# Level scores of both sequences in two row groups, one masked copy per level, products behind the projection, x and z units in turn

### What does this kernel compute?

```python
xn = layernorm(x)                                  # x: 32 x 512 x 256
xz = einsum('bld,ed->ble', xn, W_in)               # 1024 outputs: x_in and z, 512 each
x_in, z = split(xz, 2, axis=-1)
xc = silu(causal_conv4(x_in, conv_w) + conv_b)
Bm, Cm, dt = split(einsum('bld,ed->ble', xc, W_x)) # 64, 64, 1 (softplus on dt)
h  = exp(A * dt_t) * h + x_t[:, None] * (B_t * dt_t)   # scan over 512 tokens
y_t = einsum('bds,bs->bd', h, C_t)
y  = (y + xc * D) * silu(z)
out = x + einsum('bld,od->blo', y, W_out) + (xn @ expert_w[argmax(xn @ gate_w + gate_b)] + expert_b)
```

### What does the change do?

Each level has one group of scores, in which the matmuls of the two sequences alternate between the partitions 0 to 63 and 64 to 127 and between two PSUM banks; the two banks no longer alternate by level, so a level waits for the copy of the one before. One masked copy per level moves both sequences. Units are x, z, x, z; a level's scores come after each of the first seven x units, and all `cross` groups and first-sequence products after the sixteenth unit, and on ScalarE their copies too.

```diff
--- before.py
+++ after.py
@@ -36,7 +36,8 @@
 STAGE = STAGE_B + STAGE_C
 B_LOGIT, B_BC, B_CT, B_LGT, B_BT, B_EXP, B_RANK = 0, 2, 5, 6, 7, 8, 20
 C_TRA, C_XA, C_XB, C_TRB = 21, 25, 27, 29
-LEV = 2 * LEVELS
+LEV = LEVELS
+SLOT = 2
 YOUT = 2 * CD + 4
 SOFTPLUS = 14
 ROUTE = 10
@@ -44,8 +45,7 @@
 TILE_RING = 8
 
 
-UNITS = [(0, 0, 0), (0, 0, 1), (0, 1, 1), (0, 1, 0), (0, 2, 0), (0, 2, 1), (0, 3, 1), (0, 3, 0),
-         (1, 0, 0), (1, 0, 1), (1, 1, 1), (1, 1, 0), (1, 2, 0), (1, 2, 1), (1, 3, 0), (1, 3, 1)]
+UNITS = [(ab, c, z) for ab in range(2) for c in range(CD) for z in range(2)]
 LAG = 2
 X_UNIT = [UNITS.index((v // CD, v % CD, 0)) for v in range(2 * CD)]
 OF_KIND = [sum(1 for w in UNITS[:u + 1] if w[2] == UNITS[u][2]) for u in range(4 * CD)]
@@ -207,7 +207,9 @@
         a_neg = sb("a_neg", [P, DS])
         gb = sb("gb", [E, 1])
 
-        proj_bank, stage_bank, level_bank, yout_bank = (banks(n) for n in ("proj", "stage", "level", "yout"))
+        proj_bank, stage_bank, yout_bank = (banks(n) for n in ("proj", "stage", "yout"))
+        level_two = ctx.enter_context(nc.psum_tensor("level", [P, 2, 512], F32))
+        level_bank = [level_two[:, ab, :] for ab in range(2)]
 
         code = rows[:, 0:QB * E].rearrange("p (k e) -> p k e", e=E)
         reset = rows[:, 64:128]
@@ -371,7 +373,6 @@
                 return proj_bank[k % 2]
 
             stage = Use(stage_bank, stage_full, stage_copied)
-            level = Use(level_bank, level_full, level_done)
             yout = Use(yout_bank, yout_full, yout_done)
 
             def turn_x(m, ab, k):
@@ -461,14 +462,15 @@
                     ins = pe.transpose(ps[:, c * P:(c + 1) * P], blk(xc[n.par], ab, j)[:, c, :], ident[:, :])
                 ins.then_inc(stage_full, 1)
 
-            def score(n, ab, l):
+            def scores(n, l):
 
                 after(pe, kq_ready, n.count(LEVELS, l + 1))
-                ps = level.begin(n, LEV, ab * LEVELS + l)
+                after(pe, level_done, n.count(LEV, l))
                 for j in range(KB):
-                    kq = fac[ab * DS:(ab + 1) * DS, l, j * P:(j + 1) * P]
-                    right = kq.rearrange("p (g t h) -> p g t h", t=2, h=1 << l)[:, :, 1, :]
-                    ins = pe.matmul(ps[:, j * P // 2:(j + 1) * P // 2], kq, right, start=True, stop=True)
+                    for ab in range(2):
+                        kq = fac[ab * DS:(ab + 1) * DS, l, j * P:(j + 1) * P]
+                        right = kq.rearrange("p (g t h) -> p g t h", t=2, h=1 << l)[:, :, 1, :]
+                        ins = pe.matmul(level_bank[ab][:, j * P:j * P + P // 2], kq, right, start=True, stop=True)
                 ins.then_inc(level_full, 1)
 
             def cross(n, ab):
@@ -487,7 +489,7 @@
 
             def product_y(n, ab, c):
                 if c == 0:
-                    after(pe, level_done, n.count(LEV, (ab + 1) * LEVELS))
+                    after(pe, level_done, n.count(LEV, LEVELS))
                     after(pe, stage_copied, n.count(STAGE, (C_TRB if ab else C_XB)  + (KB if ab else 0)))
                 ps = yout.begin(n, YOUT, ab * CD + c)
                 for j in range(KB):
@@ -521,20 +523,15 @@
                         turn_xc(n, 0, j)
                 if do_ab:
                     turn_x(m, 1, 0), turn_x(m, 1, 1)
-                for u in range(8):
-                    if do_cd and u < LEVELS:
-                        score(n, 0, u)
+                for u in range(16):
                     if do_ab:
                         project(m, u)
+                    if do_cd and u % SLOT == 0 and u // SLOT < LEVELS:
+                        scores(n, u // SLOT)
                 if do_cd:
                     cross(n, 0), cross(n, 1)
-                for u in range(8):
-                    if do_ab:
-                        project(m, 8 + u)
-                    if do_cd and u < LEVELS:
-                        score(n, 1, u)
-                    if do_cd and u % 2:
-                        product_y(n, 0, u // 2)
+                    for c in range(CD):
+                        product_y(n, 0, c)
                 if do_cd:
                     for j in range(KB):
                         turn_xc(n, 1, j)
@@ -663,20 +660,14 @@
                         staged(n, C_TRA + j, xct[:, j, :], bank(n, C_TRA + j)[:, :])
                 if do_ab:
                     high_part(m, 2), high_part(m, 3)
-                    units(m, range(8))
-                if do_cd:
-                    cross_copy(n, 0), cross_copy(n, 1)
-                if do_ab:
-                    units(m, range(8, 11))
-                for c in range(CD):
-                    if do_cd and c < CD - 1:
-                        gated_high(n, 0, c)
-                    if do_ab:
-                        units(m, range(11 + 2 * c, min(13 + 2 * c, 16)))
-                if do_ab:
+                    units(m, range(16))
                     for v in range(2 * CD):
                         if X_UNIT[v] > 15 - LAG:
                             silu_x(m, v)
+                if do_cd:
+                    cross_copy(n, 0), cross_copy(n, 1)
+                    for c in range(CD - 1):
+                        gated_high(n, 0, c)
                 if do_cd:
                     for j in range(KB):
                         staged(n, C_TRB + j, xct[:, j, :], bank(n, C_TRB + j)[:, :])
@@ -788,6 +779,7 @@
             def clear_gm(n, ab):
 
                 if ab == 0:
+                    dve.wait_ge(wout_split, 2)
                     after(dve, diag_ready, n.count(1, 1))
                 after(dve, yout_full, n.plus(-1).count(YOUT, (ab + 1) * CD))
                 for j in range(KB):
@@ -795,21 +787,20 @@
                                             None, ALU.mult)
                 ins.then_inc(gm_cleared, 1)
 
-            def mask_level(n, ab, l):
-                u = ab * LEVELS + l
-                after(dve, level_full, n.count(LEV, u + 1))
+            def mask_level(n, l):
+                after(dve, level_full, n.count(LEV, l + 1))
                 if l:
-                    after(dve, level_done, n.count(LEV, u))
+                    after(dve, level_done, n.count(LEV, l))
                 else:
-                    after(dve, gm_cleared, n.count(2, ab + 1))
+                    after(dve, gm_cleared, n.count(2, 2))
                 dve.wait_ge(large_ready, 1)
                 pass_waits(dve, dve_passed)
                 h, g, w = 1 << l, P // 2 >> l, P // 2
-                right = gm[:, ab, :].rearrange("p (j g t h) -> p j g t h", j=KB, t=2, h=h)[:, :, 0:g, 1, :]
+                right = gm[:, :, :].rearrange("p a (j g t h) -> p (a j) g t h", j=KB, t=2, h=h)[:, :, 0:g, 1, :]
                 dve.copy_predicated(right, masks[:, l * w:(l + 1) * w].rearrange("p (g h) -> p g h", h=h).unsqueeze(1)
-                                    .to_broadcast([P, KB, g, h]),
-                                    level_bank[u % 2][:, 0:KB * w].rearrange("p (j g h) -> p j g h", j=KB, h=h)
-                                    ).then_inc(level_done, 1)
+                                    .to_broadcast([P, 2 * KB, g, h]),
+                                    level_two[:, :, :].rearrange("p a (j r) -> p (a j) r", j=KB)[:, :, 0:w]
+                                    .rearrange("p k (g h) -> p k g h", h=h)).then_inc(level_done, 1)
 
             def gate_y(n, ab, c):
                 u = ab * CD + c
@@ -945,25 +936,19 @@
                 if do_ab:
                     low_part(m, 0), low_part(m, 1)
                 if do_cd:
-                    clear_gm(n, 0)
+                    clear_gm(n, 0), clear_gm(n, 1)
                 if do_ab:
                     low_part(m, 2), low_part(m, 3)
-                for u in range(8):
-                    if do_cd and u < LEVELS:
-                        mask_level(n, 0, u)
+                for u in range(16):
+                    if do_cd and u % SLOT == 1 and u // SLOT < LEVELS:
+                        mask_level(n, u // SLOT)
                     if do_ab:
                         project(m, u)
                 if do_cd:
-                    clear_gm(n, 1)
-                for u in range(8):
-                    if do_ab:
-                        project(m, 8 + u)
-                    if do_cd and u < LEVELS:
-                        mask_level(n, 1, u)
-                    if do_cd and u % 2:
-                        gate_y(n, 0, u // 2)
-                        if u > 1:
-                            gated_low(n, 0, u // 2 - 1)
+                    for c in range(CD):
+                        gate_y(n, 0, c)
+                        if c:
+                            gated_low(n, 0, c - 1)
                 if do_ln:
                     ln_stats_of(l)
                 if do_cd:
```

### What does the profiler show before the change?

One profiled execution on the slowest core, in us unless ns is written; L12 is line 12 of the kernel. 1 busy time (PEld: TensorE's weight loads), 2 busy tenths in 40 slices (PEclk: granted clock), 3 DMA queues, 4 the chain that ended last, 5 costly groups with the idle time before them and its releaser, 6 DMA issues. The chain is left out here.

```text
span 1905.6 us, 31979 instructions
## 1 busy us (share of the span) xinstructions
PE 1756.2 (92%) x9744; PEld 1392.2 (73%) x9745; DVE 1224.4 (64%) x2930; ACT 706.1 (37%) x1419; POOL 482.3 (25%) x483
## 2 busy tenths in 40 slices
PE   5799999999999999999999999999999997977877
PEld 4677777777877787778777877777777876766655
DVE  4767676666767676767666767666676757454544
ACT  3434444433444343434434344434344432122221
POOL 1111303030303030302121120303030304355565
PEclk9899999999999999999999999999999997988888
DMA  4010202020202011110102020202020102477775
GB/s 129 6 39 1 89 1 89 1 91 1 89 1 91 1 51 39 43 49 28 62 19 73 4 86 2 90 1 89 1 89 1 68 0 87 144 229 229 222 226 172
DMA packets 97503, 130.22 MB, mean 68 GB/s; under 512 B 12796, under 2 KB 83967, under 8 KB 97216
## 3 DMA queue, kind: packets, MB, share of 16 engines
q1 hardware_dynamic: 77664, 75.43, 13.2%
q0 software_dynamic: 19680, 52.79, 7.7%
HBM read 75.41 MB, written 53.81 MB: 68 GB/s over the span
## 5 line engine op out<-in xcount | busy, mean ns | idle before, releaser
L777 DVE SCALAR_TENSOR_TENSOR xc<-proj,convs,xc 128x511 f32<-128x511 f32 (+2 forms) x384 | 287.1, 748 | 178.9 <-ACT xc L626 165.8
L494 PE MATMUL yout<-gm,xct 128*128 128x512 f32 (+3 forms) x1024 | 298.5, 440 | 0.7 <-issue 0.7
L471 PEld LDWEIGHTS level<-fac 64*128 64x128 f32 x1792 | 221.1, 192 | 84.7 <-issue 82.2
L494 PEld LDWEIGHTS yout<-gm,xct 128*128 128x128 f32 x1024 | 184.8, 191 | 109.7 <-issue 63.4
L471 PE MATMUL level<-fac 64*128 64x64 f32 x1792 | 250.9, 282 | 10.4 <-DVE gm L809 10.4
L398 PE MATMUL proj<-xt_hi,win_hi 128*128 128x512 f32 x512 | 227.2, 444 | 8.4 <-DVE xc L777 7.6
L1114 POOL DMA_INDIRECT xs_dram<-xn,pos x128 | 126.6, 989 | 335.4 <-DVE pos L917 301.3
L398 PE MATMUL proj<-xt_lo,win_hi 128*128 128x512 f32 x512 | 204.5, 399 | 0.0
L398 PE MATMUL proj<-xt_hi,win_lo 128*128 128x512 f32 x512 | 203.9, 398 | 0.0
L626 ACT ACTIVATE xc<-proj,convs 128x512 f32<-128x512 f32 x128 | 99.5, 777 | 238.4 <-PE proj L398 238.4
L821 DVE SCALAR_TENSOR_TENSOR xc<-xc,convs,yout 128x512 f32<-128x512 f32 x128 | 95.5, 746 | 125.1 <-PE yout L494 125.0
(11 more groups left out here) (167 smaller groups left out, 3178.5 us busy)
## 6 DMA issues: line engine op xcount, KB each, us to landing
xn<-xs_dram SPq DMA_DIRECT2D x136, 128.5 KB, 3.0
xc<-rs_dram SPq DMA_DIRECT2D x136, 128.0 KB, 3.2
xn<-in_x SPq DMA_DIRECT2D x16, 1024.0 KB, 7.9
res<-in_x SPq DMA_DIRECT2D x16, 1024.0 KB, 5.7
out_x<-xc,pos POOLq DMA_INDIRECT x136, 3.7
xs_dram<-xn,pos POOLq DMA_INDIRECT x128, 2.6
rs_dram<-res,pos POOLq DMA_INDIRECT x128, 2.4
xc<-in_ew SPq DMA_DIRECT2D x1, 2048.0 KB, 19.0
```

Of the source, the lines that this page charges most:

```text
L471: ins = pe.matmul(ps[:, j * P // 2:(j + 1) * P // 2], kq, right, start=True, stop=True)
L494: ins = pe.matmul(ps[:, j * P:L], xct[:, j, c * P:(c + 1) * P], gm[:, ab, j * L:(j + 1) * L - j * P], start=(j == 0), stop=(j == KB - 1))
L777: ins = dve.scalar_tensor_tensor(out_c[:, s:L], proj_bank[u % 2][:, 0:L - s], convs[:, c, DC - 1 - s:DC - s], out_c[:, s:L], ALU.mult, ALU ...
```

### What were the times without the change?

| | before |
|---|---|
| median of 3 runs | 1905.05 us |
| profiled execution, span | 1907.42 us, 1905.6 us |
| granted TensorE clock | 0.963 |
| PE busy, weight loads | 1756.2 us (92%), 1392.2 us (73%) |
| VectorE, ScalarE busy | 1224.4 us (64%), 706.1 us (37%) |
| level scores (L471), PE busy | 250.9 us |
| masked copies (L809), VectorE busy | 115.8 us, 224 copies |
| PE waits for a convolution's bank, whole run | 7.6 us, 6 times |

### What did the forecast say?

TensorE was taken to bound the kernel; a step's stretch stayed at 50.2 us (36.9 units, 4.5 cross, 8.8 products) against 50.3, plus about 7 us for the prologue and 4 for the last step: 1916 us, range 1880 to 1955.

### What happened to the run time?

Run time went up by 1.1%.

The kernel after took 1927.82 us (median of 8 runs, 1917.47 to 1938.81), against 1905.8 us for the one before (8 runs, 1902.61 to 1910.34): a ratio of 1.0109, 95% interval 1.0072 to 1.0145. It is about 1.1% slower. The profiled execution took 1934.97 us, with a span of 1932.8 us and a granted clock of 0.952.

A forecast was written before the change was run, and what follows sets the result against it.

The forecast's parts named there:

- Side by side: Level scores on TensorE: 16 instructions cost about 1.1 us if both row groups work together, saving some 8 us per step.
- The bank's chain: From an x unit's start through tap and convolution to its bank being free: 4.8 us, TensorE waiting some 0.5 us per pair.
- The exposed cross groups: After the last pair of units: the cross groups and their copies take 4.5 us instead of 3.1, behind the last silu.
- The sum of the stretch: TensorE from a step's first unit to the transposes: 50.2 us after the change against 50.3 before.
- 7 x 4.8 + 3.1: The units of a step: seven pairs at 4.8 us and 3.1 us for the last pair, given as 36.9 us.
- four products at 2.15 us: The products at the end of a step's stretch, entered in the sum as 8.8 us.
- the two rounded-up terms: In the sum of a step: 36.9 us for the pairs of units and 8.8 us for the four products.
- the prologue: Before the full steps: with no scores to fill the 4.8 us, it pays about 7 us.
- the last step: At the last step, levels now wait for their copies in turn, costing about 4 us.
- The chance of a gain: Whole kernel faster, chance 0.26: row groups side by side, bank's chain about 0.4 us shorter, near 3 us saved per step, about 1873 us.

### Why was the prediction right?

The prediction said slower, 1916 us against 1905, and the kernel took 1927.8 us. It was right that the change gains nothing, and right for the reason that it gave; that the kernel came out slower, and not equal, was in good part luck.

The main cause is this. Running the scores of both sequences side by side does halve their time on TensorE (busy 250.9 to 129.4 us), but no x unit can start before VectorE has finished the convolution of the unit that last held its PSUM bank. That chain (matmuls of the unit, ScalarE's tap, VectorE's convolution, restart) takes 4.88 us per pair of an x and a z unit. With half the score groups, and with the products moved behind the units, TensorE has only 4.03 us of work in a pair to cover it, the pace that it showed with a shorter convolution. With two of the three convolution steps left out, the changed kernel took 1793.6 us and the kernel before 1892.7 us: freed from the chain, the same change gains 99 us; with it, it loses 22.

In what follows a step projects one pair of sequences in 16 units, 8 of x and 8 of z, while it forms scores and products of the pair before; the stretch is TensorE's time in a step from its first unit to the transposes that follow the products.

- *Side by side.* The prediction took 1.1 us for 16 score instructions if the two halves of the partitions (the row groups) work together. They took 1.04 us, as 8 in one row group did before (1.03 us). The Trainium skill says, in "TensorEngine Tiling (Array Packing)", Tiling Modes, Key Properties, that different tiles can load weights and multiply in parallel; this pair of numbers agrees.
- *The bank's chain.* Predicted 4.8 us per pair of units, from tap, convolution and restart read before; measured 4.88 to 4.96 in each of the 15 steps. The wait in it, predicted as 0.5 us, measured 0.59, but TensorE's own work in a pair is 4.03 us and not the 4.3 us of the prediction, so the chain costs 0.85 us a pair. The prediction blamed the bank, which is the same for all x units; that reason is too narrow. With the old order of units, in which x units change banks, the waits were 76.0 us instead of 73.7 and the time 1929.1 us. What counts is the work between a unit and the next use of its bank. The Trainium skill, in "TensorEngine Tiling (Array Packing)", Performance Considerations, PSUM Bottleneck, warns that tiling speeds up the array and not the emptying of PSUM. Here it was the emptying of the neighbours in the pipeline, not of the scores.
- *The exposed cross groups.* The prediction gave the two groups of scores between blocks 4.5 us instead of 3.1, since ScalarE's copies of them stand behind a silu that waits for the last convolution. They took 4.4 us, with a wait of 1.36 us in each of 15 steps. With the copies put ahead of that silu the wait went, and the kernel took 1908.7 us.
- *The sum of the stretch.* Predicted 50.2 us against 50.3; measured 50.4 against 50.34 where the clock stayed up. But 50.2 is not what the prediction's terms add up to: 7 x 4.8 + 3.1 is 36.7 us and not 36.9, and four products at 2.15 us are 8.6 and not 8.8. As written, the terms give 49.8 us, and over 15 steps a time of about 1909 us, practically no change. The eight pairs took 37.2 us and the products 8.7, so the two rounded-up terms happened to lie near what came out.
- *What made it slower.* The terms named for that were mis-sized: 7 us for the prologue, which has no scores to fill its waits, and 4 us for the last step, where 3.3 us and a gain of 0.8 us (last step and experts together) were measured. Most of the loss was not foreseen: in 7 of 15 steps of the profiled run TensorE's clock fell to 1.2 GHz after the wait at the cross groups and slowed the products, about 17 of the 27 us by which the two profiled spans differ. Another 4.7 us came from the head of the step, where the first unit waits for VectorE. VectorE now clears the score matrices of both sequences ahead of the low parts of x that this unit needs, which is the likely reason; no run tested it alone. So the direction came out right largely through causes that the prediction did not have.
- *The chance of a gain.* The prediction gave it 0.26, by a chain about 0.4 us shorter. The chain was not shorter. That a shorter one turns the result round is what the run with two convolution steps left out shows.

### What carries over to other kernels?

Before work is taken off the busy engine, ask what that work was covering: here the score groups and products between the units hid a chain over two other engines, and the saving ended where the chain became visible. Add up, per round, the engine's work that is left and the time from a buffer's fill to its release, and expect the larger of the two. Filling the wait with useless work, or making the saved work longer again at no cost, is a cheap way to show that the engine is no longer the bound: two extra matmuls (0.47 us) per pair left the time at 1924.0 us, and score groups of 1.53 us instead of 1.04 at 1922.8.

### What did the runs show of the hardware?

- Behind a TensorE wait of 1.36 us, ahead of the second of the two groups of scores between blocks, the clock fell to 1.2 GHz in 7 of 15 steps of one run of the changed kernel. With that wait gone and 112 waits of about 0.6 us left, it fell in the products of none of 15 steps (in one it was low at the head of the units); with the short waits filled and the long one left, it fell in 4. So the long wait, and not the short ones, goes with the drop in the products, by one profile of each kernel. Why some steps fell and others not stays open. The runs of the changed kernel spread more (1917 to 1939 us, before 1903 to 1910), and the slowest has the lowest granted clock (0.950, against 0.965 in the fastest); how much of the spread the drop in the products makes was not measured.
- Without the drop in the products, the later parts of the steps, between the transposes behind the products and the head of the next step, grew by 10.3 us over the run, with a low clock in 12 of 14 of them instead of 8 (5 in the kernel before). That the one brings about the other is not shown.
- Sixteen score instructions took 1.04 us with the row groups alternating and 1.53 us as eight and eight, where before a group of eight in a single row group took 1.03 us, so that two of them took 2.06 us. That the middle case is not 2.06 was not expected, and its cause stays open.
